# A mixture-of-experts tail: the last eight experts' weights go to memory of their own, and each engine works one whole expert group at a time

**Profile.** How to read it: one execution, slowest core, us unless ns; L and a number is a source line. 1 busy time by engine, 2 the same in 40 slices (tenths; PEclk the granted TensorE clock), 3 DMA queues, 4 the chain that set the end, 5 groups by cost and what they waited for, 6 DMA issues and landing times.

```text
span 194.7 us, 4030 instructions
## 1 busy us (share of the span) xinstructions
PE 166.9 (86%) x1388; PEld 117.2 (60%) x1388; DVE 146.0 (75%) x438; ACT 116.6 (60%) x267; POOL 103.6 (53%) x109
## 2 busy tenths in 40 slices
PE   0688899699799899998989996797786898989794
PEld 0364464464564576587867882143444897889793
DVE  2899969999999679969999985698695634142073
ACT  3186989999979954460689989540432553443200
POOL 5387999819604000393999892000678873573400
PEclk9996999999999999999999999999999999999999
DMA  5978820000000000000322352400126378517656
GB/s 119 380 234 256 268 65 0 0 0 0 0 3 2 0 0 0 5 2 0 111 108 108 113 190 80 162 0 0 30 54 198 100 173 234 129 17 214 221 213 221
DMA packets 15076, 19.51 MB, mean 100 GB/s; under 512 B 2512, under 2 KB 9936, under 8 KB 15056
## 3 DMA queue, kind: packets, MB, share of 16 engines
q1 hardware_dynamic: 13968, 17.94, 28.2%
q0 software_dynamic: 1088, 1.31, 3.6%
HBM read 12.69 MB, written 6.55 MB: 99 GB/s over the span
## 4 chain that ended last, share of the span: by engine, by line
PE 32%; DVE 23%; POOL 15%; issue 14%; ACT 9%; DMA 5%; SPq 0%; POOLq 0%; DVEq 0%; ACTq 0%
DVE conv L1193 14%; PE bank L1090 8%; POOL gate_z L494 8%; PE bank L987 4%; POOL rstd L411 4%; ACT xn L537 3%; ACT xhat L537 3%; PE bank L1109 3%; PE bank L876 2%; DVE st L1167 2%; PE bank L973 2%; PE bank L904 2%; DMA xs<-in_x 2%; PE bank L1074 2%; DMA gate_z<-norm_rows,slot_row 2%
## 5 line engine op out<-in xcount | busy, mean ns | idle before, releaser
L1193 DVE SCALAR_TENSOR_TENSOR conv<-u,vec,conv 128x127 f32<-128x127 f32 (+5 forms) x48 | 42.7, 935 | 1.6 <-ACT conv L630 1.1
L411 POOL TENSOR_TENSOR rstd<-var,minus_half 128x8 f32<-128x8 f32 (+1 forms) x16 | 21.8, 1364 | 22.1 <-DVE var L1175 16.7
L494 POOL DMA_INDIRECT gate_z<-norm_rows,slot_row x16 | 16.9, 1057 | 22.1 <-DVE slot_row L1384 17.6
L761 PE MATMUL bank<-win_t,ident 128*128 128x128 f32 (+1 forms) x86 | 26.8, 445 | 0.0
L761 PEld LDWEIGHTS bank<-win_t,ident 128*128 128x128 f32 x86 | 13.4, 198 | 9.2 <-issue 8.8
L1090 PE MATMUL bank<-gate_z,conv 128*128 128x128 bf16 x288 | 16.6, 219 | 1.7 <-issue 1.7
L876 PE MATMUL bank<-xn_t,win_t 128*128 128x512 f32 x32 | 16.2, 613 | 1.6 <-ACT xn_t L562 1.6
L1090 PEld LDWEIGHTS bank<-gate_z,conv 128*128 128x128 bf16 x288 | 16.1, 98 | 2.2 <-issue 2.2
L1109 PE MATMUL bank<-gate_z,experts 128*128 128x128 f32 x128 | 16.2, 278 | 1.3 <-issue 1.3
L987 PE MATMUL bank<-wout_g,y 128*128 128x128 f32 x128 | 16.3, 281 | 0.7 <-DVE y L1306 0.7
L537 ACT ACTIVATE xhat<-hs,neg_shift,rstd 128x128 f32<-128x128 f32 x28 | 11.5, 483 | 8.6 <-POOL neg_shift L413 8.6
(11 more groups left out here) (211 smaller groups left out, 351.0 us busy)
## 6 DMA issues: line engine op xcount, KB each, us to landing
experts<-in_w SPq DMA_DIRECT2D x48, 128.0 KB, 3.1
norm_rows<-xhat SPq DMA_DIRECT2D x8, 256.0 KB, 2.1
sum_rows<-hs SPq DMA_DIRECT2D x8, 256.0 KB, 2.2
hs<-sum_rows SPq DMA_DIRECT2D x8, 256.0 KB, 5.2
out<-hs SPq DMA_DIRECT2D x7, 256.0 KB, 2.5
xs<-in_x SPq DMA_DIRECT2D x3, 512.0 KB, 6.4
xs<-in_x SPq DMA_DIRECT2D x2, 256.0 KB, 4.0
y<-in_w_mod SPq DMA_DIRECT2D x1, 384.0 KB, 4.6
```

The costliest lines, as they stand in the source:

```text
L411: ins = pool.tensor_tensor(r, var[:, kind, b, j0:j0 + n], minus_half[:, 0:n], ALU.pow)
L494: pool.indirect_dma_start(out=picked[:, t // B, t % B, :], out_offset=None, in_=norm_rows, in_offset=bass.IndirectOffsetOnAxis(ap=slot_row ...
L761: pe.matmul(dest[:, 0:n], ident[:, :], win_t[:, 0:n], start=True, stop=True)
L1193: ins = dve.scalar_tensor_tensor(out=out, in0=seen, scalar=tap, in1=out, op0=ALU.mult, op1=ALU.add)
```

**Old kernel.**

| What | Value |
|---|---|
| median of three runs | 195.95 us |
| the profiled execution | 196.51 us |
| its span in the trace | 194.7 us |
| TensorE / VectorE / ScalarE / GpSimd busy | 166.9 / 146.0 / 116.6 / 103.6 us |
| granted TensorE clock, mean | 0.989 |
| first products of the 16 experts (L1109), TensorE busy | 16.2 us |
| scatter matmuls (L1090, 288), TensorE busy | 16.6 us |
| last gather (L494) begins on GpSimd | 159.85 us |
| last matmul ends | 191.91 us |

**Reference program.**

```python
# x [4,1024,128]; sa, ca, ga, sb, cb, gb: rows of 128 for each batch, from (silu(c) @ wmod)
h = _layernorm(x) * (1 + ca) + sa
x = x + ga * attn(h)       # layernorm, W_in, causal conv of 4 taps, silu, linear scan, gate, W_out
h = _layernorm(x) * (1 + cb) + sb
x = x + gb * ffn(h)

def ffn(h):                                   # b=4, s=1024, d=128; E=16 experts, DFF=256
    p = softmax((silu(h @ router_w1) @ router_w2).transpose(0, 2, 1), axis=-1)
    weight, index = top_k(p, 32)              # each expert picks 32 tokens of each batch
    weight = weight / (weight.sum(-1, keepdims=True) + 1e-9)
    picked = vmap(lambda h, i: h[i])(h, index)
    hidden = silu(einsum('becd,edf->becf', picked, w1)) * einsum('becd,edf->becf', picked, w2)
    value = einsum('becf,efd->becd', hidden, w3) * weight[..., None]
    return scatter_add(zeros(b, s, d), index, value)
```

**Patch.** Tiles that are dead by the tail (`u`, the modulation rows, `c_block`, `wout_g`, two small state tiles) become views of five larger buffers, and experts 8 to 15 have their weights there. Experts 8 to 11 are loaded ahead of the first stores of the output stretch of the attention half, when the convolution is done, and experts 12 to 15 after the last of those stores. In the tail TensorE works the four experts of a group, then the next group's transposes, then the group's output; ScalarE puts the three parts of a group between the silus of the next group; VectorE weights a group's output right after the group's last product. The first two `remainder` steps stand ahead of the third `add_rows`, four of the eight one-hots built ahead move in between the experts, and TensorE scatters seven output units ahead instead of six.

```diff
+        SIZE = 2 * DFF + FH * D
+        over_u = sb("over_u", [P, 3 * SIZE])
+        over_mod = sb("over_mod", [P, 2 * B * D])
+        over_c = sb("over_c", [P, STEPS * INNER])
+        over_w = sb("over_w", [P, B * M * D])
+        over_state = sb("over_state", [P, 2 * B * CH])
...
+        weights = [experts[:, e] for e in range(SLOTS)] + [over_u[:, i * SIZE:(i + 1) * SIZE] for i in range(3)] + [
+            over_mod[:, 0:SIZE], over_c[:, 0:SIZE], over_c[:, SIZE:2 * SIZE], over_w[:, 0:SIZE], over_state[:, 0:SIZE]]
...
-        NEXT_ROWS = (2, 1, 2, None)
# the queue of SyncE
+            def load_expert(e):
+                sp.dma_start(weights[e][:, 0:DFF], w1[e]).then_inc(in_expert[e], 16)
+                sp.dma_start(weights[e][:, DFF:2 * DFF], w2[e]).then_inc(in_expert[e], 16)
+                sp.dma_start(weights[e][:, 2 * DFF:].rearrange("p (f d) -> p f d", f=FH), w3[e]).then_inc(
+                    in_expert_out[e], 16)
             for e in range(SLOTS):
-                load_expert_in(e)
-                load_expert_out(e)
+                load_expert(e)
+            sp.wait_ge(xn_ready, 2 * B)
+            sp.wait_ge(conv_done, 2 * B)
+            for e in range(SLOTS, SLOTS + 4):
+                load_expert(e)
...
             keep_x1(B - 1, 1)
-            for g in range(SLOTS // G, NG):
-                for e in range(G * g, G * (g + 1)):
-                    load_expert_in(e)
-                for e in range(G * g, G * (g + 1)):
-                    load_expert_out(e)
+            sp.wait_ge(out_mm, UNITS)
+            for e in range(SLOTS + 4, E):
+                load_expert(e)
# GpSimd
             add_rows(1)
-            add_rows(2)
             remainder(1, 0)
             remainder(1, 1)
+            add_rows(2)
             add_rows(3)
# ScalarE, after the silu of expert e = 4 g + q
-                if g >= DG + 1 and q == G - 1:
-                    part(g - 1, 0)
-                if g >= DG + 2 and q < 2:
-                    part(g - 2, q + 1)
-                if q == NEXT_ROWS[g]:
+                if g > DG and q < 3:
+                    part(g - 1, q)
+                if q == G - 1 and g + 1 < NG:
                     chosen_norm(g + 1)
-            part(NG - 2, 1)
-            part(NG - 2, 2)
             for i in range(3):
                 part(NG - 1, i)
# TensorE
-            EARLY, AHEAD = 3, 6
+            EARLY, AHEAD = 3, 7
...
                 ins.then_inc(ffn_mm, 1)
-                if q == NEXT_ROWS[g]:
+                if g == 0 and q >= 2:
+                    row_out(q - 2)
+                if q == G - 1 and g + 1 < NG:
+                    pick_transposes(g + 1)
                     if g == 0:
-                        keep_busy(scatter_bank[0], W)
-                    pick_transposes(g + 1)
-                if 0 <= e - 2 < DE:
-                    row_out(e - 2)
-                if q == 1 and g >= DG + 1:
-                    expert_out(g - 1)
-                if q == G - 1 and g >= DG + 2:
-                    for n in range(EARLY):
-                        scatter(n, g - 2)
+                        row_out(2)
+                        row_out(3)
+                    else:
+                        expert_out(g)
+            for n in range(EARLY):
+                scatter(n, DG)
             expert_out(NG - 1)
 
-            pe.wait_ge(hidden_ready, E)
             for n in range(EARLY, AHEAD):
-                for g in range(DG, NG - 2):
-                    scatter(n, g)
-            for n in range(AHEAD):
-                scatter(n, NG - 2)
+                scatter(n, DG)
+            for g in range(DG + 1, NG - 1):
+                for n in range(AHEAD):
+                    scatter(n, g)
# VectorE
-            HOTS_FIRST = min(2, NG - DG)
+            HOTS_FIRST = 1
...
-                if 0 <= e - 2 < DE:
-                    expert_rows(e - 2)
+                if e == 3:
+                    expert_rows(0)
...
+                if e == G - 1:
+                    for k in range(1, DE):
+                        expert_rows(k)
                 if e < B * (NG - DG - HOTS_FIRST):
                     one_hot(DG + HOTS_FIRST + e // B, e % B)
-                if g >= DG + 1 and q == 1:
-                    expert_value(g - 1)
-            expert_value(NG - 1)
+                if g >= DG and q == G - 1:
+                    expert_value(g)
```

**Outcome.** Slower: a run takes 2.2% more time than it did.

The changed kernel takes 201.0 us (median of four runs, 200.69 to 201.41) against 196.39 us for the kernel before beside it: 1.0223 times the time before, with a 95% interval of 1.0185 to 1.026. It is slower by 4.6 us; the forecast was 196.9 us, at most 198.8.

A forecast was written before the change was run, and what follows sets the result against it. TensorE was taken to set the end in the tail: group 3's output 1.8 us later, less 1.2 for the covered wait, plus about 0.4 for row additions, made 1.0 us slower: 196.9 us, between 194.2 and 198.8.

The forecast's parts named there:

- The mechanism: Tail, ScalarE: three parts between the next group's silus, alternating with GpSimd, take 4.43 us and hold back the group's output.
- the two rounds: Tail, group 1's output to group 3's: about 8.9 us per round, 17.8 us instead of 14.0, 3.8 more.
- The step that failed: Tail, GpSimd's queue: row additions can delay a remainder, costing about 0.4 us.
- Group 1's output ended early: Tail: group 1's output ends about 2 us earlier, near 160.3, no longer waiting for the next group's experts.
- the wait ahead of group 3's scatters: Tail, TensorE: 24 more scatters put ahead of group 3's cover a wait of 1.18 us, giving back 1.2.
- the microsecond that was forecast: Tail, last gather: may land about a microsecond earlier with weight loads off the DMA queues in this stretch.
- The strongest way to the other side: Tail: parts do not delay silus, GpSimd being free; TensorE runs gapless, about 193 us; faster overall had chance 0.22.

**Why the prediction was wrong.**

- **The mechanism was right, its size was not.** The prediction said that the three parts of a group (its output, split into bf16 by ScalarE and GpSimd in turns), put between the next group's silus, hold the group's output back, and make the two rounds from group 1's output to group 3's 17.8 us long instead of 14.0. Measured, they took 21.5 us (159.47 to 181.00). The main cause of the 4.6 us is that ScalarE now waits for GpSimd between two silus, while GpSimd has other work in front: ScalarE stood for 3.28 us ahead of one part, and TensorE, which needs the silu behind it, for 4.16 us. With the order of the parts put back (on ScalarE, GpSimd and VectorE, the rest as changed) the kernel took 0.9987 times the time before, against 1.0223 for the change. With GpSimd's share of the split (the remainders) left out, and so no wait of ScalarE for GpSimd, it took 0.9826.
- **The step that failed** is the term that gave GpSimd's row additions, "which can delay a remainder", about 0.4 us. With the additions only moved behind the remainders the two rounds took 17.5 us in a trace, close to the forecast 17.8; with them in front, 21.5. So the term was 4.0 us, with the fall of the clock told below in it. Those 3.6 us more are about what lies between the forecast of 1.0 us slower and the measured 4.6; two smaller misses, group 1's output 0.8 us earlier than forecast and an end 0.8 us longer, cancel.
- **Where the additions struck.** The excess lies in the first round: the rounds took about 12.6 and 8.9 us, and 8.9 was forecast for each. A row addition and the last gather stood first in GpSimd's queue when the first remainder was due: the part was ready at 161.50 us and the remainder ran from about 163.9. From the first part to the third it then took 6.8 us, and not the 4.4 that the prediction had read in a stretch in which nothing else stood in GpSimd's queue. In the second round the remainder again stood behind a row addition, which itself had waited 4.20 us for the one before it to land; but by then the part was late as well (ready at 174.09, remainder from 174.51). With three of the four additions left out, one trace showed the first remainder at 161.87 and group 3's output ending at 176.89 instead of 181.00. No kernel time shows the 4.0 us by itself: with the additions moved back the sums were read so late that the kernel took 1.0151 times the time before, and with three left out the times scattered from 196.28 to 203.15 us.
- **A term that was not seen: the clock.** TensorE, idle for 4.16 us, went on at a granted clock of 0.51, and group 2's output took 3.6 us and not 1.95. This is in the first round of 12.6 us, but the chain that ended last does not pass through it: from 163.94 to 178.2 us it runs through GpSimd's remainders and row additions, and ScalarE's parts between them. With that gap filled by matmuls nobody reads, the output took its full speed and the kernel still took 201.01 us, since the next remainder waited for the row addition all the same. In that trace the clock fell at group 3's output instead; executions of it with a higher mean clock took 199.57 and 200.47 us, so a share of about a microsecond is not excluded.
- **What was right.** Group 1's output ended early (forecast 160.3, measured 159.47), and the wait ahead of group 3's scatters was covered (forecast 1.2 us, measured 15.5 down to 14.2 from the end of group 3's output). The last gather landed about 2.5 us after its start instead of 3.74, the microsecond that was forecast; but it began 1.2 us later (161.06 against 159.85), so the transposes that wait for it began at 163.64 in place of 163.63.
- **The end behind the last matmul was left out.** It takes 3.6 us instead of 2.8. The first of the stores (2 MB in all) begins 5.1 us ahead of the last matmul's end instead of 6.4. With the loads alone, which leaves six units scattered ahead, it was 2.8 again; in the runs with seven ahead whose end follows the last matmul, 3.4 to 3.7. That the seventh unit does it, by bringing the eight results closer together, is likely but was not run by itself.
- **The strongest way to the other side** was about 193 us, if the parts do not hold the silus back because GpSimd is free. Without the remainders, where ScalarE waits for GpSimd nowhere, the kernel took 193.7 us. But GpSimd was not free, and freeing it of the additions was not enough: with them moved behind the remainders, and only the last gather in front, TensorE still stood idle for 2.33 us ahead of group 2's output.
- **The sum by runs.** The early loads gain 0.8% (0.9917 alone). On top of them the new order costs about 3% (1.0223 against 0.9917); the order of the parts is 2.4% of it (1.0223 against 0.9987). The 0.7% that is left, TensorE's order and the one-hots, lies within intervals that overlap (0.9875 to 0.9959 and 0.9943 to 1.003) and stays open.

**What to carry to other kernels.**

When a step that another engine must answer is put between the steps of a tight loop, price the answer by what stands in that engine's queue at that time, and not by how fast it answers when it is free. Look there above all for steps that wait for a DMA of their own: one such wait, 4 us long here, reaches every engine that waits for a later step of the same queue. Taking loads out of a busy stretch and reordering the engines are two changes: here the first, run alone, gained 0.8%, and by the ratio of the two runs the second lost about 3%.

**What the runs showed of the hardware.**

- A row addition by indirect DMA (128 rows of 512 bytes added into DRAM) took 5.01 us from its start to its landing in the changed kernel and 4.91 in the run that filled TensorE's idle gap with matmuls, but 3.40 and 3.32 when it stood behind the remainders of group 2. In all four stretches the DMA engines moved little, 18 to 25 GB/s. What makes the difference was not found.
- The granted clock fell to about half (0.50 and 0.51) after TensorE's idle stretches of 4.16 us (changed kernel) and 2.7 us (gap filled, ahead of group 3's output). After 2.33 us, with the row additions moved behind the remainders, it stayed at 1.00; after 2.23 us, with the order of the parts put back, it was 1.00 for another 1.2 us of scatters and then 0.50. So the length of the idle stretch alone does not tell these cases apart.
